# Second attention: the value products issued in two halves, with the order maxima, scores, values in every granule

## The edit

In the second attention `values` takes which halves it works on. Each granule is now maxima, scores, (turn of the maxima), values of the same half of the block of keys in front. The semaphore of the value products counts two for each block, and ScalarE's and SyncE's waits on it are doubled to match. The first attention keeps its order.

```diff
-                def values(u, j):
+                def values(u, j, halves=(0, 1)):
                     b, pair = u // PAIRS, u % PAIRS
-                    mine = [(g, half, q0) for g, (half, jj, q0) in enumerate(granules) if jj == j]
+                    mine = [(g, half, q0) for g, (half, jj, q0) in enumerate(granules) if jj == j and half in halves]
                     known = u * ng + mine[-1][0] + 1
                     pe.wait_ge(s[f"exp_done{l}"], exps(known) if l else known)
-                    if j == 0 and u:
+                    if j == 0 and u and 0 in halves:
                         pe.wait_ge(s[f"o_copied{l}"], u)
...
-                        if l == 0 and not (both and half == 1):
+                        if l == 1 or not (both and half == 1):
                             maxima(q)
                         if g == 0:
                             pe.wait_ge(s[f"m_in_{u % 2}{l}"], 32 * (u // 2 + 1))
                         scores(u, g)
-                        if l == 1 and half == 0:
-                            maxima(q)
+                        if l == 1:
                             turns(q)
-                            maxima(q + 1)
-                        elif l == 1:
-                            turns(q)
+                            if g + 16 * u >= 2:
+                                values((u * TB + j - 1) // TB, (j - 1) % TB, (half,))
...
-                        if half == 1:
+                        if l == 0 and half == 1:
                             if j:
                                 values(u, j - 1)
...
-                values(U - 1, TB - 1)
+                if l == 1:
+                    values(U - 1, TB - 1, (0,))
+                    values(U - 1, TB - 1, (1,))
+                else:
+                    values(U - 1, TB - 1)
...
-                            act.wait_ge(s["pv_done1"], u * TB + j - 1)
+                            act.wait_ge(s["pv_done1"], 2 * (u * TB + j - 2) + half + 1)
...
-                    act.wait_ge(s[f"pv_done{l}"], (u + 1) * TB)
+                    act.wait_ge(s[f"pv_done{l}"], (u + 1) * TB * (l + 1))
```

More of the change, by code:

```diff
@@ L482, in _ @@
                 if x == 0:
-                    sp.wait_ge(s["pv_done1"], U * TB)
+                    sp.wait_ge(s["pv_done1"], 2 * U * TB)
                 if x >= 2:
```

## What the kernel has to compute

```python
q = split(x @ Wq.T + bq)
k = split(x @ Wk.T + bk)
v = split(x @ Wv.T + bv)
q_stp = q @ Wqs.T + bqs
k3 = k @ Wks.T + bks
v3 = v @ Wvs.T + bvs
cross_kv = jnp.cross(k3, v3, axis=-1)
scores = (jnp.einsum('bhqd,bhkd->bhqk', q, k)
          + jnp.einsum('bhqc,bhkc->bhqk', q_stp, cross_kv)) * temp
attn = jax.nn.softmax(scores, axis=-1)
out = jnp.einsum('bhqk,bhkd->bhqd', attn, v)
```

## The kernel as it stood

| | |
|---|---|
| median of 3 runs | 1352.3 us |
| profiled execution | 1353.33 us, span 1351.5 us |
| busy over the span | PE 86%, DVE 79%, ACT 64%, POOL 20% |
| 700 to 750 us (second attention) | PE 42.79 of 50 us, DVE 45.42, ACT 42.58, granted clock 1.00 |
| 600 to 760 us, ACT exponentials, 228 of 512 columns | 123.7 us busy, 26.0 us idle before them |
| value products' line in the chain that ended last | 15% of the span, the most of any line |

### Profiler output for the unedited kernel

How to read it: one execution, slowest core, us unless ns; L and a number is a source line. 1 busy time by engine, 2 the same in 40 slices (tenths; PEclk the granted TensorE clock), 3 DMA queues, 4 the chain that set the end, 5 groups by cost and what they waited for, 6 DMA issues and landing times.

```text
span 1351.5 us, 20413 instructions
## 1 busy us (share of the span) xinstructions
PE 1158.2 (86%) x6774; PEld 613.0 (45%) x6774; DVE 1073.9 (79%) x2064; ACT 867.6 (64%) x1557; POOL 271.7 (20%) x379
## 2 busy tenths in 40 slices
PE   6578888897689897758888888888998999999997
PEld 3223322233467663311111111112776778787876
DVE  7778888864889868488998998995887787777786
ACT  5256666663412322527888888887776787887885
POOL 4243001003000200230000000131033233333323
PEclk9679999998689989868999999999999999999999
DMA  5111111102000000011111010100102212112120
GB/s 147 39 28 33 33 37 37 35 7 67 1 0 0 1 1 0 4 36 27 23 29 27 22 32 22 27 6 4 65 1 63 63 32 64 33 36 59 32 72 23
DMA packets 61377, 42.92 MB, mean 32 GB/s; under 512 B 41079, under 2 KB 50426, under 8 KB 59098
## 3 DMA queue, kind: packets, MB, share of 16 engines
q1 hardware_dynamic: 61274, 41.63, 12.4%
HBM read 23.83 MB, written 1.18 MB: 19 GB/s over the span
## 4 chain that ended last, share of the span: by engine, by line
PE 52%; DVE 21%; ACT 14%; issue 11%; SPq 1%; DMA 1%; POOL 0%; DVEq 0%; ACTq 0%; POOLq 0%
PE PS L648 15%; PE PS L622 6%; ACT PB L1151 6%; PE PS L845 5%; PE PS L979 4%; PE PS L597 4%; PE PS L980 4%; PE PS L981 4%; ACT HMH L1366 3%; DVE HML L1869 3%; ACT XH L1363 2%; DVE X L1679 2%; DVE NMA L1523 2%; PE PS L837 1%; PE PS L545 1%
## 5 line engine op out<-in xcount | busy, mean ns | idle before, releaser
L1151 ACT ACTIVATE PB<-PS 128x512 f32<-128x512 f32 x476 | 258.3, 594 | 50.0 <-PE PS L622 37.3
L1869 DVE TENSOR_TENSOR HML<-XH,HMH 128x512 fp32r<-128x512 f32 x256 | 199.4, 794 | 78.6 <-ACT HMH L1366 76.1
L648 PE MATMUL PS<-PB,VA 128*32 128x512 f32 (+3 forms) x1792 | 252.9, 563 | 0.0
L1363 ACT ACTIVATE XH<-PS,B 128x512 f32<-128x512 f32 x256 | 182.9, 715 | 38.4 <-PE PS L981 34.9
L1156 ACT ACTIVATE PB<-PS 128x1024 f32<-128x1024 f32 (+1 forms) x192 | 149.3, 813 | 87.4 <-PE PS L632 85.9
L1366 ACT ACTIVATE HMH<-PS,B 128x512 fp32r<-128x512 f32 x256 | 184.4, 720 | 0.0
L1508 DVE TENSOR_REDUCE NMA<-PS 128x2 f32<-128x1024 f32 x128 | 156.8, 1225 | 31.2 <-PE PS L591 29.0
L1508 DVE TENSOR_REDUCE NMB<-PS 128x2 f32<-128x1024 f32 x128 | 155.7, 1216 | 0.0
L2184 POOL TENSOR_TENSOR hT<-hT,HX 128x512 f32<-128x512 f32 x64 | 96.6, 1509 | 268.0 <-DVE HX L1878 267.8
L622 PE MATMUL PS<-QT,KT 64*128 64x512 bf16 x476 | 94.0, 387 | 47.7 <-ACT PB L1151 47.6
L1520 DVE CUSTOM_DVE_ANT_0 HX<-PS,CAUSAL 128x128 f32<-128x128 f32 (+3 forms) x256 | 115.5, 488 | 23.5 <-PE PS L597 22.2
(11 more groups left out here) (284 smaller groups left out, 1809.2 us busy)
## 6 DMA issues: line engine op xcount, KB each, us to landing
PB<-chosen SPq DMA_DIRECT2D x16, 1024.0 KB, 4.7
KT<-KP SPq DMA_DIRECT2D x192, 32.0 KB, 2.0
QT<-QP SPq DMA_DIRECT2D x192, 32.0 KB, 2.0
hT<-OT SPq DMA_DIRECT2D x64, 32.0 KB
X<-in_L_attn_x SPq DMA_DIRECT2D x2, 512.0 KB, 4.9
CSV<-in_rope SPq DMA_DIRECT2D x1, 1024.0 KB, 7.4
QT<-ZERO SPq DMA_DIRECT2D x32, 32.0 KB, 2.0
QT<-NMT SPq DMA_DIRECT2D x64, 6.0 KB
```

The source lines that it names most:

```text
L648: last = mm(PS[c0:c0 + 32, 6 + l, q0:512], VA[:, v0:v0 + 32], PB[:, 2 * (j % 2) + half, a, q0:512], start=j == 0, stop=j == (3 if l == 0 a ...
L1151: A(PB[:, 2 * (j % 2) + half, a, :], PS[:, single_at["s", n, a] % 3, :], ACT.Exp).then_inc(s["exp_done1"], 1)
L1363: A(HMF[:, f, :], PS[:, 2 + f, :], ACT.Gelu_apprx_tanh, bias=B1[:, e, f:f + 1])
L1869: V.tensor_tensor(HML[:, at, :], HMF[:, f, :], HMH[:, at, :].bitcast(F32), ALU.subtract).then_inc(s["g_lo"], 1)
```

## Forecast, written ahead of the run

The prediction took TensorE to become the limit in the second attention; 61 us for blocks, 6 us at unit borders and 3 us for the last blocks made 1352 + 70, about 1420 us, range 1396 to 1436 us.

## Timing with the edit

Slower: a run takes 4.8% more time than it did.

The changed kernel takes 1417.85 us (median of 4 runs, 1410.16 to 1418.58), the kernel before 1352.33 us beside it. The ratio is 1.0476 with a 95% interval from 1.0446 to 1.0506: slower by 65.5 us. Ratio and interval come from the single runs and not from the medians, so they differ a little from the quotient of the medians; so it is for the experiments too.

A forecast was written before the change was run, and what follows sets the result against it.

The forecast's parts named there:

- A half issued apart costs as much as both together: Second attention, TensorE: value products of each half issued apart cost the full 0.99 us.
- A block grows from 2.55 to 3.08 us, times 116 blocks, 61 us: Second attention: granules of 1.54 us make a block 3.08 us instead of 2.55; 0.53 us times 116 blocks, 61 us.
- The alternative of 0.22 us from scores to values: Second attention, TensorE: spacing of 0.22 us instead of 0.32 us before the values would give near 1400 us.
- TensorE becomes the limit and the other engines wait: Second attention: at 3.08 us for a block, TensorE becomes the limit and both other engines wait for it.
- A wait at the unit borders for the copy of the result: At 15 unit borders the first half's values wait for ScalarE's copy, behind two exponentials: 0.4 us each, 6 us.
- The last 12 blocks, without maxima: The last 12 blocks of the second attention, without maxima, lose perhaps 0.3 us each, 3 us.
- The sum, 61 + 6 + 3 = 70 us: Whole kernel: 61 us for 116 blocks, 6 us at unit borders, 3 us for the last 12 blocks; 1352 + 70.
- The new order is meant to take ScalarE's wait of 0.25 us away: Second attention: the order is meant to remove ScalarE's 0.25 us wait for scores in each 2.55 us block.
- The way to the other side: Half-sized value groups overlap following products; VectorE's 0.19 us is the most to win per block: 1330 us; faster by over 1%: 3%.

## Afterwards

### Why the prediction was right, and where a term was not

The forecast was 1420 us, slower; the measured time is 1417.85 us against 1352.33 before, a ratio of 1.0476.

**The main cause.** In the second attention the value products of the two halves of the queries write to different groups of 32 output columns. Issued together, their eight instructions run side by side and the next product starts 1.00 us behind them; issued in separate granules, each half's four instructions take 0.98 us of their own. With the old order of maxima and scores kept and only the halves set apart, the kernel took 1415.23 us against 1353.49: 62 us. Leaving out nearly all value products of one half in the kernel before saved nothing (1351.27 us, ratio 0.9994). Spreading each half over all four groups of output columns, with the same multiplications but results in other places, brought the step down to 0.57 us and the changed kernel to 1346.73 us. The Trainium skill, page "TensorE: Matmul & The Clock Gate", section "Part 3: Packing small matmuls — row/col tiling", says that products whose outputs lie on distinct groups of 32 partitions run concurrently in one array. By that rule two of the four groups stand idle when one half is issued alone; these runs agree, with 1.05 us for four instructions and 1.06 us for eight.

**Point by point.**

- *A half issued apart costs as much as both together.* Right, 0.98 us measured for 0.99 us. The figure came from the first attention, where a late block of keys has only one half of queries: the same form, already in the trace, standing alone.
- *A block grows from 2.55 to 3.08 us, times 116 blocks, 61 us.* It is 3.04 us (granules of 1.52 us), so 0.49 times 116, 57 us. The steps measured are 0.23 us from maxima to scores, 0.31 us from scores to values, 0.98 us for the values.
- *The alternative of 0.22 us from scores to values, which would have given 1400 us.* It did not occur. The step was 0.31 us, as it was before the change behind a pair of score products of 512 columns.
- *TensorE becomes the limit and the other engines wait.* Right: in the middle of the stage PE shows no idle time, ScalarE waits 0.43 us and VectorE 0.29 us per granule, and the chain of waits holds TensorE alone.
- *A wait at the unit borders for the copy of the result, 0.4 us each, 6 us.* The wait is there, 4.6 us in 15 times, so 0.31 us each, but as a term of the difference it is nothing. The kernel before also lost time once per unit: its unit of 20.99 us is 0.6 us longer than eight blocks of 2.55 us, the changed kernel's unit of 24.88 us by 0.56 us. The unit grew by 3.89 us, which is eight times 0.49 us.
- *The last 12 blocks, without maxima, lose 0.3 us each, 3 us.* This term was too small. The last unit alone, 8 of these blocks, grew from 17.18 to 24.18 us, 7.0 us or 0.9 us per block; with the four blocks ahead of it the 12 cost about 8 us (an estimate: the last two units grew by 3.2 and 7.0 us, less 2.0 us for the four blocks among them that have maxima). In the last unit of the kernel before, the first products of the feed-forward part fill TensorE, and the chain of waits holds TensorE's lines from 924.7 to 932.8 us and again from 938.7 to 945.5 us. There an extra step of 0.98 us shows almost in full. Only from 932.9 to 938.6 us did ScalarE set the pace, with eight exponentials in 7.58 us.
- *The sum, 61 + 6 + 3 = 70 us.* The runs give about 57 + 0 + 8 = 65 us, for 65.5 us measured. The main term is right by its mechanism; that the total is only 5 us off is partly luck, since 10 us too much in the first two terms stands against 5 us too little in the third.
- *The new order is meant to take ScalarE's wait of 0.25 us away.* The prediction took this intent over and put no price on the order itself. With the value products back together and the new order kept (with the finer semaphore counts, for which no exponential waited), the kernel took 1376.61 us against 1353.49. The maxima now stand between the values and the next scores, in the loop that sets the block: an exponential frees a bank, scores fill it, values and the next scores follow, and the next exponential starts; the loop grew from 2.55 to 2.76 us, by about one step of maxima, 0.23 us. A return to 1335 to 1360 us, expected for that run, did not come for this reason. The prediction lost nothing by it, because with TensorE the limit the order hardly matters: 1415.23 us in the old order, 1417.85 us in the new.
- *The way to the other side, overlap of the half-sized groups with the products behind them, 1330 us.* It did not happen: the next product, on all output columns, starts 0.98 us behind the values in every granule.

### What to carry to other kernels

Before a group of small products is cut into smaller groups to even out the work, look at which output columns of the array each piece fills: pieces that ran side by side cost their full length each once another product stands between them. Look in the trace for a place where the piece already stands alone, and cut so that every piece still fills all groups (here by query columns within a half, 0.57 us instead of 0.98; the kernel that showed it leaves its results in other places than the rest takes them from, and the price of taking them from there was not measured). A new wait counts only by what the place cost before: here 4.6 us of new waits at the borders added nothing. In a loop between two engines, an instruction that has time to spare still costs its length when it stands between the one that frees a buffer and the one that fills the next.

### What was not expected of the hardware

Cutting two products of 512 columns into four of 256 on four groups of output columns doubled the instructions, from four to eight, and the step still fell from 0.98 to 0.57 us, nearly by half. Four instructions of 256 columns on two groups had taken 0.56 us in the first attention. The price of the extra weight loads does not show: eight loads took 0.16 us in all against 0.14 us for four. The order of PE's queue, with the work unchanged and PE idle 0.62 us per block, was worth 23 us.
